# Routing of the first mixture of experts done inside the attention ahead of it, with four banks for maxima and three for scores

### Which function is being tuned?

```python
x = L0_attn_x                                        # 16 x 512 x 128
h = layernorm(x) * (1 + ca) + sa
x = x + ga * L0_attn(h)                              # 16 heads of 8, decay on distance, softmax
h = layernorm(x) * (1 + cb) + sb                     # from here: routing of the first experts
lp = pad(softmax(h @ lang_w.T + lang_b))             # 4 languages
ew = lp[..., idx] + lp[..., idx + 1]                 # idx = arange(8) % 4
p = softmax(h @ router_w.T + router_b + 0.1 * ew)    # 8 experts
top_p, top_i = top_k(p, 2); top_p = top_p / top_p.sum()
x = x + gb * sum(top_p * expert(h, top_i))           # hidden 512, gelu
# second layer: windowed attention, 8 experts, one of them per token
```

### What was edited?

`route` is gone, and its call; `decayed_attention` takes its operands. Batch b - 1 is normalised, modulated and projected to logits in steps 8 to 15 of batch b; the choice of experts for batch b - 2 is cut into 21 pieces of VectorE work placed behind single maxima of batch b, its ranks follow in step 11, and its scatter is done in steps 0 to 3 of batch b + 1. The normalisation moves from VectorE to ScalarE and the modulation to GpSimd. PSUM logits and ranks are copied to SBUF by ScalarE. Sequences of what is left follow the loop. The rows behind each expert's list are zeroed by eight direct transfers at an address read from a register, in place of 16 indirect ones. `pmax` has four banks and `psco` three. Six small loads are added to the start, for which TensorE waits. In the cut diff, declarations of tiles and semaphores and the body of `route` are left out.

```diff
-NMAX = 3
-NSCO = 4
+NMAX = 4
+NSCO = 3
+PICKED, RANKED = 19, 16
...
@@ -277,6 +339,12 @@
                 out.append(("O", NU * b + f // 4 - 1))
             if f == 6 and b > 0:
                 out.append(("WO", b - 1))
+            if f == 11 and b > 1:
+                out.append(("RK", b - 2))
+            if f == 13 and b > 0:
+                out.append(("H2", b - 1))
+            if f == 15 and b > 0:
+                out.append(("LG", b - 1))
...
+                def load_shifts(b):
+                    if b >= 1:
+                        sp.wait_ge(h2_ready, b)
+                    sp.dma_start(mod2[:], shifts[b].unsqueeze(0).to_broadcast([P, 2, D])).then_inc(mod2_in, 16)
+                def store_places(b):
+                    sp.wait_ge(placed, b + 1)
+                    sp.dma_start(place_out[b], place2[b % 2][:]).then_inc(place_done[b % 2], 16)
+                    sp.dma_start(weight_out[b], wts[b % 2][:]).then_inc(place_done[b % 2], 16)
...
+                    if b > 0:
+                        load_shifts(b - 1)
...
+                    if b > 1:
+                        store_places(b - 2)
+                    if b == 0:
+                        sp.wait_ge(blank, 1)
+                        for q in range(NE):
+                            o = NE * REGION + q * TILE
+                            sp.dma_start(xs[o:o + TILE, :].rearrange("(p c) d -> p (c d)", c=2), zero[:]).then_inc(zeroed, 16)
                 store_out(NB - 1)
+                load_shifts(NB - 1)
+                store_places(NB - 2)
+                store_places(NB - 1)
+                sp.wait_ge(ends_ready, 2)
+                sp.dma_start(cnt_out, ends[0:1, :]).then_inc(zeroed, 16)
+                for e in range(NE):
+                    row = sp.value_load(endi[0:1, e:e + 1], min_val=0, max_val=(NE + 1) * REGION - TILE)
+                    sp.dma_start(xs[bass.ds(row, TILE), :].rearrange("(p c) d -> p (c d)", c=2), zero[:]).then_inc(zeroed, 16)
+                sp.wait_ge(zeroed, 16 * (2 * NE + 1))
                 sp.wait_ge(out_done, 16 * NB)
+                for par in range(2):
+                    sp.wait_ge(place_done[par], 32 * (NB // 2))
...
+                def turn_modulated(b):
+                    pe.wait_ge(h2_ready, b + 1)
+                    out = free_sco(("H2", b))
+                    for c in range(NC):
+                        last = nc.tensor.transpose(out[:, c * P:(c + 1) * P], h2[b % 2][:, c, :], ident[:])
+                    last.then_inc(sco_full, 1)
+                def logits(b):
+                    pe.wait_ge(sco_free, sco_use["H2", b] + 1)
+                    out = free_sco(("LG", b))
+                    for c in range(NC):
+                        last = nc.tensor.matmul(out[:, c * NL:(c + 1) * NL], h2T[:, c * P:(c + 1) * P], wr[:],
+                                                start=True, stop=True, skip_group_check=True)
+                    last.then_inc(sco_full, 1)
+                def ranks(b):
+                    pe.wait_ge(chosen, PICKED * b + RANKED)
+                    out = free_sco(("RK", b))
+                    nc.tensor.matmul(out[:, 0:(NC + 1) * NE], triu16[:], both[:].rearrange("p c e -> p (c e)"),
+                                     start=True, stop=False, skip_group_check=True)
+                    for d in range(1, NC + 1):
+                        last = nc.tensor.matmul(out[:, d * NE:(NC + 1) * NE], ones16[:],
+                                                both[:, 0:NC + 1 - d, :].rearrange("p c e -> p (c e)"),
+                                                start=False, stop=(d == NC), skip_group_check=True)
+                    last.then_inc(sco_full, 1)
...
@@ -570,6 +705,10 @@
                 turn_heads(NU * NB - 1)
                 turn_tokens(NB - 1)
                 project_out(NB - 1)
+                ranks(NB - 2)
+                turn_modulated(NB - 1)
+                logits(NB - 1)
+                ranks(NB - 1)
...
+                def normalise2(b):
+                    act.wait_ge(nmr2_ready, b + 1)
+                    if b >= 1:
+                        act.wait_ge(scaled2, b)
+                    for c in range(NC):
+                        last = nc.scalar.activation(xn2[:, c, :], xout[:, c, :], ACT.Identity,
+                                                    bias=nmr2[:, c:c + 1], scale=rstd2[:, c:c + 1])
+                    last.then_inc(xn2_ready, 1)
+                def keep_modulated(b):
+                    src = full_sco(("H2", b))
+                    if b >= 1:
+                        act.wait_ge(sco_full, sco_use["LG", b - 1] + 1)
+                    nc.scalar.activation(h2T[:], src[:], ACT.Copy).then_inc(sco_free, 1)
+                def keep_logits(b):
+                    src = full_sco(("LG", b))
+                    if b >= 1:
+                        act.wait_ge(chosen, PICKED * (b - 1) + 1)
+                    nc.scalar.activation(logit[:].rearrange("p c e -> p (c e)"), src[:, 0:NC * NL], ACT.Copy).then_inc(sco_free, 1)
+                def keep_ranks(b):
+                    src = full_sco(("RK", b))
+                    if b >= 1:
+                        act.wait_ge(based, b + 1)
+                    nc.scalar.activation(pre[:], src[:, 0:(NC + 1) * NE], ACT.Copy).then_inc(sco_free, 1)
+                def exponentials2(b, which):
+                    act.wait_ge(shifted, 2 * b + which + 1)
+                    v = lang[:, :, 0:4] if which == 0 else prob[:]
+                    nc.scalar.activation(v, v, ACT.Exp).then_inc(exp2, 1)
...
+                    if f == 2 and b > 1:
+                        exponentials2(b - 2, 0)
+                    if f == 5 and b > 1:
+                        exponentials2(b - 2, 1)
+                    if f == 10 and b > 0:
+                        normalise2(b - 1)
...
+                        dve.wait_ge(xn2_ready, b)
...
+                def statistics2(b, piece):
+                    if piece == 0:
+                        dve.wait_ge(xout_ready, b + 1)
+                        for c in range(NC):
+                            last = nc.vector.bn_stats(stat2[:, c, :], xout[:, c, :])
+                        last.then_inc(stats2, 1)
+                    if piece == 1:
+                        dve.wait_ge(stats2, 3 * b + 1)
+                        if b >= 1:
+                            dve.wait_ge(nmr2_ready, b)
+                        for c in range(NC):
+                            last = nc.vector.bn_aggr(mv2[:, c, :], stat2[:, c, :])
+                        last.then_inc(stats2, 1)
+                    if piece == 2:
+                        dve.wait_ge(stats2, 3 * b + 2)
+                        nc.vector.tensor_scalar(mv2[:, :, 1], mv2[:, :, 1], LN_EPS, None, ALU.add).then_inc(stats2, 1)
+                def shift2(b):
+                    dve.wait_ge(rstd2_ready, b + 1)
+                    if b >= 1:
+                        dve.wait_ge(xn2_ready, b)
+                    nc.vector.scalar_tensor_tensor(out=nmr2[:], in0=mv2[:, :, 0], scalar=-1.0, in1=rstd2[:],
+                                                   op0=ALU.mult, op1=ALU.mult).then_inc(nmr2_ready, 1)
...
+                def choose(b, piece):
+                    lg, pr = lang[:, :, 0:4], prob[:]
+                    if piece == 0:
+                        dve.wait_ge(sco_free, sco_use["LG", b] + 1)
+                        nc.vector.tensor_tensor(lg, logit[:, :, NE:], rbias[:, NE:].unsqueeze(1).to_broadcast([P, NC, 4]), ALU.add)
+                        nc.vector.tensor_tensor(pr, logit[:, :, 0:NE], rbias[:, 0:NE].unsqueeze(1).to_broadcast([P, NC, NE]),
+                                                ALU.add).then_inc(chosen, 1)
+                        return
+                    if piece in (3, 10):
+                        dve.wait_ge(exp2, 2 * b + (1 if piece == 3 else 2))
+                    else:
+                        dve.wait_ge(chosen, PICKED * b + piece - (piece > 3) - (piece > 10))
+                    if piece in (1, 8):
+                        ins = nc.vector.tensor_reduce(mr[:], lg if piece == 1 else pr, AX.X, ALU.max)
+                    if piece == 2:
+                        nc.vector.tensor_tensor(lg, lg, per_token(mr[:], 4), ALU.subtract).then_inc(shifted, 1)
+                        return
+                    if piece == 9:
+                        nc.vector.tensor_tensor(pr, pr, per_token(mr[:], NE), ALU.subtract).then_inc(shifted, 1)
+                        return
+                    if piece in (3, 10):
+                        ins = nc.vector.tensor_reduce(mr[:], lg if piece == 3 else pr, AX.X, ALU.add)
+                    if piece in (4, 11, 19):
+                        ins = nc.vector.reciprocal(mr[:], mr[:])
+                    if piece == 5:
+                        ins = nc.vector.tensor_tensor(lg, lg, per_token(mr[:], 4), ALU.mult)
+                    if piece == 6:
+                        ins = nc.vector.tensor_tensor(ew[:], lang[:, :, 0:4], lang[:, :, 1:5], ALU.add)
```

(128 more changed lines are left out.)

### What does the profiler show before the change?

The page is one execution under the profiler, slowest core; times in us unless marked ns, Lnnn a source line. Parts: engine busy times, 40 slices in busy tenths (PEclk is TensorE's granted clock), DMA queues, the critical chain, the costliest instruction groups (busy, mean ns, idle before and its releaser), DMA issues. The chain is left out here.

```text
span 2678.8 us, 56182 instructions
## 1 busy us (share of the span) xinstructions
PE 1983.9 (74%) x20248; PEld 1227.2 (46%) x20248; DVE 1518.1 (57%) x5071; ACT 1153.2 (43%) x2318; POOL 1071.2 (40%) x1020
## 2 busy tenths in 40 slices
PE   1599999998999999981120399963899999299930
PEld 0133333333333333331120399962677777189930
DVE  5477777777677777744452122223687786344432
ACT  0166666566666666660000144431565554133310
POOL 0544444444444444321656211114466654300036
PEclk6589999999999999995555699985898888599975
DMA  2433333333333333202111467631222221175525
GB/s 50 146 105 110 109 111 109 108 109 103 92 109 109 110 110 105 82 12 76 64 57 48 155 231 230 229 115 46 61 67 69 59 59 38 51 262 208 182 72 145
DMA packets 235534, 288.76 MB, mean 108 GB/s; under 512 B 56157, under 2 KB 203133, under 8 KB 228989
## 3 DMA queue, kind: packets, MB, share of 16 engines
q1 hardware_dynamic: 201980, 239.88, 28.8%
q0 software_dynamic: 18176, 40.93, 4.7%
q10 hardware_dynamic: 15104, 4.39, 0.7%
HBM read 188.24 MB, written 94.77 MB: 106 GB/s over the span
## 5 line engine op out<-in xcount | busy, mean ns | idle before, releaser
L723 DVE CUSTOM_DVE_ANT_0 sd<-pmax,late 128x512 f32<-128x512 f32 x1024 | 657.8, 684 | 185.1 <-PE pmax L477 185.0
L632 ACT ACTIVATE pt<-psco 128x512 f32<-128x512 f32 x1024 | 554.1, 597 | 274.2 <-PE psco L505 262.7
L834 POOL TENSOR_TENSOR sdc<-sd,cmax 128x512 f32<-128x512 f32 x256 | 266.1, 1039 | 528.0 <-DVE cmax L723 527.2
L477 PE MATMUL pmax<-stack_k,stack_q 48*128 48x512 bf16 x1024 | 307.0, 404 | 55.1 <-DVE cmax L723 22.1
L515 PE MATMUL pot<-pt,vx 128*16 128x512 f32 x2048 | 289.5, 639 | 12.8 <-ACT oTs L638 12.3
L1465 POOL DMA_DIRECT2D ys<-e_ysb x112 | 60.6, 541 | 485.7 <-DVE e_ysb L1447 454.6
L1345 PE MATMUL e_phid<-e_xT,e_wall 128*128 128x256 f32 x896 | 235.1, 384 | 6.2 <-DMA e_wall<-pack 5.1
L505 PE MATMUL psco<-ident,sdc 128*128 128x128 f32 x1024 | 230.5, 308 | 0.0
L500 PE MATMUL psco<-stack_q,stack_k 51*128 51x128 bf16 (+2 forms) x1536 | 207.0, 277 | 18.1 <-DMA stack_q<-cT 17.9
L1360 PEld LDWEIGHTS e_py<-e_wall,e_act_out 128*128 128x128 f32 x1792 | 217.4, 192 | 5.7
L1360 PE MATMUL e_py<-e_wall,e_act_out 128*128 128x128 f32 x1792 | 217.8, 275 | 0.0
(11 more groups left out here) (285 smaller groups left out, 3318.6 us busy)
## 6 DMA issues: line engine op xcount, KB each, us to landing
e_wall<-pack SPq DMA_DIRECT2D x72, 578.0 KB, 4.1
e_wall<-pack SPq DMA_DIRECT2D x40, 836.0 KB, 4.7
stack_q<-bounceq SPq DMA_DIRECT2D x64, 384.0 KB
stack_k<-bouncek SPq DMA_DIRECT2D x64, 384.0 KB
e_xt<-xs SPq DMA_DIRECT2D x112, 128.0 KB, 2.1
ys<-e_ysb POOLq DMA_DIRECT2D x112, 128.0 KB, 2.3
bounceq<-partsq SPq DMA_DIRECT2D x32, 384.0 KB, 3.2
bouncek<-partsk SPq DMA_DIRECT2D x32, 384.0 KB, 3.2
```

Source lines behind the costliest of these rows:

```text
L477: nc.tensor.matmul(out[:], stack_q[b % 2][o:o + KMAX, 0, i, c * P:(c + 1) * P], stack_k[b % 2][o:o + KMAX, 0, i, :], start=True, stop=True ...
L632: nc.scalar.activation(pt[g % 2][:, j, :], src[:], ACT.Exp).then_inc(sco_free, 1)
L723: nc.vector.tensor_tensor_reduce(out=sd[g % 2][:, place(j), :], in0=src[:], in1=late[:, o:o + S], scale=1.0, scalar=LOWEST, op0=ALU.mult, ...
L834: nc.gpsimd.tensor_tensor(sdc[:, g % NSD], sd[g % 2][:, :, c * P:(c + 1) * P], cmax[:, u % 2, c, :].unsqueeze(2).to_broadcast([P, 4, P]), ...
```

### How long did it take before?

| | before |
|---|---|
| median of three runs | 2687.08 us (2683.19 to 2694.94) |
| profiled execution | 2680.56 us |
| its span | 2678.8 us |
| TensorE matmul busy | 1983.9 us, 74% |
| VectorE busy | 1518.1 us, 57% |
| ScalarE busy | 1153.2 us, 43% |
| GpSimd busy | 1071.2 us, 40% |
| mean granted TensorE clock | 0.834 |

### What happened to the run time?

The kernel now needs 6.6% less time.

The changed kernel took 2513.07 us (median of four, 2493.87 to 2525.03), beside 2688.65 us for the kernel before: a ratio of 0.9339, interval 0.9268 to 0.9411. The same kernel on another chip gave 2496.58 us beside 2688.78 us, 0.9287 (0.9229 to 0.9345). The four times of the first measurement spread over 31 us, and the profiled execution of it, 2493.87 us with a span of 2492.1 us, is the shortest of them.

What follows compares the result with a forecast made beforehand. The prediction took the attention to be bound by an exchange between TensorE and VectorE. From 2687 us it took off 244 for the hidden routing stage and added 70 for the attention: 2513 us, range 2450 to 2585 us.

Steps and rivals of the forecast that it cites:

- The tail: Behind the attention: serial routing chain for one batch, scatters about half beneath it, zero stores and hand-over; 50 us.
- the removed time: Between attention and experts: the 294 us routing-only stage goes, less the 50 us left behind; 244 us removed.
- The attention's added time: Attention loop: 100 us added VectorE work, partly absorbed by idle time; 4 to 5 us per batch, 70 in all.
- The slower side: Attention: waiting out score banks, small VectorE instructions and a GpSimd subtraction, over 1 us on 256 steps; 2705 us; chance 0.02.

### Why the sum came out right and some of its reasons did not

**The main cause of the gain is the stage that is gone.** Before, 293.9 us passed between the last store of the attention and the first load of the experts, in which the chip only routed; after, 35.0 us pass. That is 258.9 us, and the attention gives 73.75 us of it back, which leaves 185 of the span's 187 us. The median fell by 176 us, from 2688.7 to 2513.1 us, and by 192 us when both kernels were measured again. That the forecast of 2513 us was met to the microsecond is luck: the four times of the changed kernel lie between 2493.9 and 2525.0 us, and by its parts the forecast had 244 us removed and 70 given back, where 259 and 74 were measured. The new bank counts are not the cause: alone, in the kernel before, they brought it from 2676.7 to 2666.2 us; with the old counts put back in the changed kernel its ratio was 0.931, no other than with the new ones (0.934 and 0.929).

**The tail: the term of the sum that was too large.** The tail is what of the routing is left behind the attention. The forecast put it at 50 us and the removed time at 244; the tail measured 35, the removed time 259. The chain for one batch, from the last batch's statistics at 1281.05 us to the first scatter of that batch at 1299.58 us, took 18.5 us, where the forecast had gone by the 37 us that the old stage needed for its first pass of two batches. As forecast, half of the scatters ran beneath the chain (the eight of the batch before, from 1288.37 us on), and the eight zero transfers (8.77 us) ran beneath the other eight but for their last microsecond; the old stage had 16 such zeroing transfers on GpSimd after its scatters, up to 1493.6 us.

**The attention's added time: right in size, wrong in cause.** The forecast was 70 us, and 73.75 were measured. The reason given was above all VectorE: 100 us more work, of which idle time takes a part. The size of the work was right (803.2 us busy from 110 to 1180 us before, 900.9 us from 110 to 1250 us after, so 98 us more), in part by luck: some 19 us of it are one small instruction that runs slow beside GpSimd, which the forecast did not have. But when the choice of experts was left out for 13 batches, which took 40 us off VectorE's busy time over the span, the last output came at 1279.5 us in place of 1278.6: the choice costs next to nothing. VectorE's wait for TensorE rose from 151 to 187 us in its place. The step that failed is to price the added VectorE work by its amount, because the attention was read as bound by the exchange between TensorE and VectorE. VectorE's 83.8 us of waiting in 488 us before was room for the choice. The other 58 us of added VectorE work were not left out in any run, and one piece of it does hold TensorE up, as the next paragraph shows.

**What does cost time.** TensorE's transposes and logits were worth 5 us: leaving them out as well saved about 2 us per batch at their places, but 2.2 us came back in steps 2 to 4, where TensorE then waited up to 2.67 us for the row maxima to land in `stack_q` and ran at its lower clock behind the wait. Cutting ScalarE's normalisation and its copy to 8 columns on top of that brought the last output 16 us earlier, and took the kernel's time from 2484.8 to 2467.4 us. About 13 of these 16 us are TensorE's clock. Between the transposes at steps 10 and 13 TensorE pauses for VectorE and then for ScalarE. Four batches of 12 had pauses of 0.54 and 0.76 us there, and in all four the clock fell, to a mean of 0.68 to 0.87 over the stretch. With ScalarE's work cut four batches had the first pause, none the second, and in no batch of 12 was the mean under 0.95.

The kernel after shows the same in a stronger form. In four batches of 12 the stretch from step 10 to step 13 takes 16.4 to 16.6 us, in seven others 11.3 to 11.6 (one took 13.6). That is 20 us of the attention's added time, and in the second profile of the same kernel it is five batches. With the new banks and no routing no such stretch took over 11.9 us. Timeline of one of the four:

```profile
679.35 2.12 POOL L1157 TENSOR_TENSOR rest<-full,partsk 128x1024 f32<-128x1024 f32 x1
679.40 2.10 DVE L983 SCALAR_TENSOR_TENSOR ro_nmr<-ro_mv,ro_rstd 128x4 f32<-128x4 f32 x1
...
682.16 1.10 PE L583 MATMUL pmax<-stack_k,stack_q 48*128 48x512 bf16 x2 [1.34 <-DVE cmax L915]
...
683.80 0.51 PE L606 MATMUL psco<-stack_q,stack_k 51*128 51x384 bf16 x2 [0.54 <-ACT pt L771]
```

Windows of its stretch and of one in the batch ahead:

```profile
679.30:695.74 16.44, 13.81 (x78) 3.99 (x75) 11.72 (x37) 8.73 (x19) 10.86 (x9) 0.69 0.30 101
610.09:621.63 11.54, 10.03 (x77) 3.85 (x74) 10.48 (x31) 8.72 (x19) 7.82 (x7) 1.00 0.28 94
```

The added normalising shift on VectorE, 150 ns when alone, takes 2.1 us beside a GpSimd subtraction. TensorE waits 1.34 us for the maxima behind it and then 0.54 us for ScalarE, and its clock falls. That the two pauses bring the clock down is shown for the second by the cut of ScalarE's work; the shift was not moved or left out, so its part is argued from the rows. So these costs are not added up from busy times: what a small instruction costs depends on the pause that it leaves TensorE with.

**What stays open.** With all three cuts (choice, TensorE's blocks, ScalarE's work) the last output still comes at 1258.4 us, 53.6 us behind the kernel before and 65 behind the same attention with the new banks and no routing (1193.3 us). So most of what the routing adds to the attention is not accounted for by a run. The first batch and the last two kept all their routing work in each of them. The rows suggest one more piece. In step 8 VectorE does the added statistics of the output ahead of `full`, for which TensorE waits. Between TensorE's transposes at steps 6 and 9 the median period is 13.2 us with the new banks and no routing and 15.0 with it, and 14.7 with all three cuts; where the clock stayed up through it, 13.2, 14.2 and 14.1. Timeline of the kernel after, one such step 8:

```profile
598.04 1.51 DVE L930 SCALAR_TENSOR_TENSOR crest<-cmax,cpart 128x16 f32<-128x16 f32 x1
...
599.48 0.86 DVE L966 BATCH_NORM_STATS2 ro_stat<-xout 128x6 f32<-128x128 f32 x4
...
600.93 0.37 DVE L973 BATCH_NORM_AGGREGATE ro_mv<-ro_stat 128x2 f32<-128x6 f32 x4
...
602.56 0.68 DVE L906 TENSOR_TENSOR full<-pmax,rows 128x512 f32<-128x512 f32 x1
...
603.30 0.39 PE L583 MATMUL pmax<-stack_k,stack_q 48*128 48x512 bf16 x1 [0.97 <-DVE full L906]
```

Some 1.5 us in each of 15 batches are 22 us, some of it by way of the clock. That is argued from the rows: leaving the statistics out, or moving them, was not tried, nor was leaving out GpSimd's modulation and scatters or VectorE's placing of tokens. The wait for the row maxima, and the clock at other places than steps 10 to 13, carry a share that is not separated.

**The clock.** Within the attention the granted clock has short pieces at its lower level of 1.2 GHz in both kernels (mean 0.94 before from 110 to 1180 us, 0.93 after to 1250 us). In the kernel before it was 1.00 from 610 to 624 us; from 624 to 626 us TensorE did nothing and the mean was 0.66, and from 626 to 630 us it was 0.50. The routing stage of before ran at 0.50, the lower level, all through. Only the tail is left of that, so the mean over the span rose from 0.834 to 0.873.

**The slower side.** The forecast's case for a slower kernel was that each step would wait out the three score banks, the small VectorE instructions and a delayed GpSimd subtraction together, over 1 us in each of 256 steps. The time per batch grew from 66.56 to 71.10 us, which is 0.28 us per step, and TensorE's wait for GpSimd's diagonal blocks did not grow (26.7 us before from 110 to 1180 us, 13.4 after).

### What carries over to other kernels?

A stage that runs alone, on waits and at a low clock, can be worth hiding even if its host loses time: here 259 us went for 74. Work on an engine that waits for others may be free although that engine looks the busiest of its exchange; leave the work out and watch whether the engine just waits longer, before you call it the limit. When several engines limit a loop in turn, removing one cost moves the wait to the next, so try such cuts together and do not add them up. And look at the granted clock by stretch: here pauses of TensorE of 1.3 and 0.5 us were followed by 5 us lost in the same three steps.

### What was not expected?

Some small VectorE instructions, and only some, stretch up to fourteenfold beside GpSimd's work. The added normalising shift, 128x4 elements, a cast, and a reduction to 128x4, each by its line in the kernel after (duration ns: min/median/max):

```profile
L983 DVE SCALAR_TENSOR_TENSOR ro_nmr<-ro_mv,ro_rstd x16: 150/1730/2098, 248.3 to 1283.7; 128x4 f32<-128x4 f32 x16
L1031 DVE CAST ro_idxf<-ro_bidx x16: 165/595/600, 313.9 to 1296.8; 128x8 f32<-128x8 uint32 x16
L1011 DVE TENSOR_REDUCE ro_m<-ro_prob x16: 174/181/185, 298.7 to 1295.0; 128x4 f32<-128x32 f32 x16
```

The first alone takes 21.6 us in its 15 calls inside the loop, where 150 ns each would be 2.3 us. Its 11 long calls all end within 0.03 us of a GpSimd subtraction of `rest`; its five short ones have no GpSimd instruction beside them. In the step 8 above, the instruction of 1.51 us, 168 ns in the median of before, ends as GpSimd's 2.14 us subtraction of `partsq`, begun at 597.39 us, ends. The Trainium skill, page "SBUF — State Buffer", section "Who interferes with whom", says that a VectorE instruction with two SBUF inputs contends with a GpSimd instruction that reads SBUF, that copies and casts can contend too, and that a reduction never does on this chip. The trace agrees: the two-input shift and the cast stretch, and the reduction, which ran beside GpSimd's subtraction of `rest` in 12 of its 16 calls, keeps 174 to 185 ns. Within the choice such stretched time did not lengthen the attention, as the run without the choice shows; the shift is no part of the choice, and TensorE waits behind it as told above.
